# A first preparation reordered, two sort keys, the shared gate applied at the sum, a shifted weight load and halved stores

### What is the reference?

```python
def ffn(h):                                     # h: tokens x 256, normed
    shared = (silu(h @ sg.T) * (h @ su.T)) @ sd.T
    shared = sigmoid(h @ shared_expert_gate.T) * shared
    probs = softmax(h @ router.T)               # 64 experts
    top_vals, top_idx = top_k(probs, 8)
    top_vals = top_vals / sum(top_vals)
    for e in range(64):                         # comb: top_vals scattered to tokens x experts
        g, u = split(h @ gate_up[e].T)
        acc += (silu(g) * u) @ down[e].T * comb[:, e:e+1]
    return acc + shared

def attention(h):                               # linear attention, 16 heads of 16
    q = k = elu(h @ Wqk + bqk); v = silu(h @ Wv + bv); u = silu(h @ Wu + bu)
    out = q @ (k.T @ v)                         # by head
    return (u * layernorm(out) * g + b) @ Wo + bo
```

### What does the change do?

In the first preparation the norm statistics run two chunks ahead, TensorE routes chunk n+1 ahead of rank(n), and ScalarE copies the transposed chunk n+1 before the exponential of chunk n. The slot weights are read back out of two sorted keys in place of three, and normalised at the end. The shared expert's gate multiplies at the sum (four operations of 128x256) and no longer in a pass of its own with two 128x512 adds. The load of the odd experts' down weights becomes one contiguous DMA, shifted by 64 columns (all columns are loaded, 4 MB for 2 MB), and is issued behind the last store of normed tokens and the store of comb. Each block's result goes out in two stores of half the size.

```diff
@@ sync engine
             def store(f, q, par):
-                sp.wait_ge(ysa_ready, n + 1)
-                sp.wait_ge(ysb_ready, n + 1)
-                sp.dma_start(y_dram[bass.ds(b * BLK * P, BLK * P), :].rearrange("(t p) h -> p t h", p=P),
-                             ys[par].rearrange("p (t h) -> p t h", t=BLK)).then_inc(y_stored[par], 16)
+                for h, ready in enumerate((ysa_ready, ysb_ready)):
+                    sp.wait_ge(ready, n + 1)
+                    sp.dma_start(y_dram[bass.ds(b * BLK * P + h * 2 * P, 2 * P), :]
+                                 .rearrange("(t p) h -> p t h", p=P),
+                                 ys[par][:, h * 2 * H:(h + 1) * 2 * H].rearrange("p (t h) -> p t h", t=2)
+                                 ).then_inc(y_half_stored[2 * par + h], 16)
...
-            at_even = wd[I:P, :].rearrange("p (k u h two c) -> p k u h two c", k=KH, h=2, two=2, c=I)
-            odd = down[:, :].rearrange("p (k u h two c) -> p k u h two c", k=KH, h=2, two=2, c=I)
-            for k in range(KH):
-                for h in range(2):
-                    sp.dma_start(at_even[:, k, :, h, 0, :], odd[:, k, :, h, 1, :]).then_inc(odd_loaded, 16)
             store_xn(2 * NCH - 1)
             sp.wait_ge(comb_ready, 1)
             sp.dma_start(comb_dram, expo.rearrange("p j n -> p (j n)")).then_inc(comb_stored, 16)
+            sp.dma_start(wd[I:P, 0:E * H - I], down[:, I:E * H]).then_inc(odd_loaded, 16)
             experts(1)
@@ ScalarE, prepare
                 xT_out(0)
+                apply_first(1)
                 for n in range(NCH):
                     logits_out(n)
+                    if n + 1 < NCH:
+                        xT_out(n + 1)
                     exp(n)
-                    if n + 1 < NCH:
-                        apply_first(n + 1)
-                        xT_out(n + 1)
+                    if n + 2 < NCH:
+                        apply_first(n + 2)
                     sT_out(n)
@@ VectorE, router_weights
-                dve.wait_ge(weight_step, s0 + 4)
-                nc.vector.tensor_tensor(expo, repl, top_rec[:, :, None].broadcast_to([P, TT, E]), ALU.mult
-                                        ).then_inc(weight_step, 1)
-                dve.wait_ge(weight_step, s0 + 5)
-                nc.vector.tensor_scalar(wi, expo, float(1 << 15), None, ALU.mult).then_inc(weight_step, 1)
-                dve.wait_ge(weight_step, s0 + 6)
-                nc.vector.scalar_tensor_tensor(out=expo, in0=expo, scalar=float(1 << 15), in1=wi,
-                                               op0=ALU.mult, op1=ALU.subtract).then_inc(weight_step, 1)
-                nc.vector.tensor_tensor(repl, e17, wi, ALU.add).then_inc(weight_step, 1)
+                nc.vector.tensor_tensor(key_hi, e4, repl, ALU.add).then_inc(weight_step, 1)
...
+                nc.vector.tensor_tensor(expo, key_hi, e4, ALU.subtract).then_inc(weight_step, 1)
+                nc.vector.tensor_tensor(expo, repl, expo, ALU.subtract).then_inc(weight_step, 1)
@@ VectorE, slot_weights
-                for r, src in enumerate((e17, repl, key_lo)):
+                for r, src in enumerate((key_hi, key_lo)):
                     for j in range(TT):
                         nc.vector.max(keys[:, r, j * TOPK:(j + 1) * TOPK], src[:, j, :]).then_inc(v8_step, 1)
...
@@ VectorE, shared_gate and add_shared
-                nc.vector.tensor_tensor(act_s, act_s, sgate[:, 1, :, None].broadcast_to([P, TT, I]), ALU.mult
                                         ).then_inc(shared_gated, 1)
...
-                for h in range(2):
-                    nc.vector.tensor_tensor(flat(c, h), flat(c, h), sy_ps[h][:, :], ALU.add
-                                            ).then_inc(x_shared, 1)
+                for j in range(TT):
+                    xc = x[:, c * TT + j, :]
+                    nc.vector.scalar_tensor_tensor(out=xc, in0=sy_ps[j // 2][:, j % 2 * H:(j % 2 + 1) * H],
+                                                   scalar=sgate[:, 1, j:j + 1], in1=xc, op0=ALU.mult, op1=ALU.add
+                                                   ).then_inc(x_shared, 1)
@@ VectorE, prepare
                 ln_stats(0, 0)
+                ln_stats(1, 1)
                 for n in range(NCH):
-                    if n + 1 < NCH:
-                        if n == 1:
-                            dve.wait_ge(x_rest_loaded, 16)
-                        ln_stats(n + 1, n + 1)
                     router_top(n)
                     if n:
                         add_shared(n - 1, n - 1)
+                    if n + 2 < NCH:
+                        if n == 0:
+                            dve.wait_ge(x_rest_loaded, 16)
+                        ln_stats(n + 2, n + 2)
                     router_weights(n, n)
@@ TensorE, prepare
                 for n in range(NCH):
-                    rank(n, n)
                     if n + 1 < NCH:
                         transpose_x(n + 1)
+                        route(n + 1)
+                    rank(n, n)
                     shared_T(n)
-                    if n + 1 < NCH:
-                        route(n + 1)
                     shared_out(n)
```

More of the change, by code:

```diff
@@ L77, in macaron_kernel @@
         iota_hi = sb("iota_hi", [P, NT + 1], F16)
-        expert17 = sb("expert17", [P, E], F32)
+        expert4 = sb("expert4", [P, E], F32)
         tok_id = sb("tok_id", [P, TOKT], F32)
@@ L127, in macaron_kernel @@
         mask = [part(TT * E // 2).bitcast(F16).rearrange("p (j n) -> p j n", j=TT) for _ in range(2)]
-        e17 = part(TT * E).rearrange("p (j n) -> p j n", j=TT)
-        wi = part(TT * E).bitcast(I32).rearrange("p (j n) -> p j n", j=TT)
+        e4 = part(TT * E).rearrange("p (j n) -> p j n", j=TT)
+        key_hi = part(TT * E).rearrange("p (j n) -> p j n", j=TT)
         key_lo = part(TT * E).rearrange("p (j n) -> p j n", j=TT)
@@ L289, in macaron_kernel @@
         ysb_ready = sem("ysb_ready")
-        y_stored = [sem(f"y_stored{i}") for i in range(2)]
+        y_half_stored = [sem(f"y_half_stored{i}") for i in range(4)]
         yb_loaded = [sem(f"yb_loaded{i}") for i in range(YR[0])]
@@ L439, in _ @@
             sp.dma_start(comb_dram, expo.rearrange("p j n -> p (j n)")).then_inc(comb_stored, 16)
+            sp.dma_start(wd[I:P, 0:E * H - I], down[:, I:E * H]).then_inc(odd_loaded, 16)
             experts(1)
-            for par in range(2):
-                sp.wait_ge(y_stored[par], 16 * (NB_OF[0] + NB_OF[1]) // 2)
+            for h in range(4):
+                sp.wait_ge(y_half_stored[h], 16 * (NB_OF[0] + NB_OF[1]) // 2)
             for i in range(2):
@@ L522, in combine @@
             def combine(f):
-                for par in range(2):
-                    pool.wait_ge(y_stored[par], 16 * sum(NB_OF[0:f + 1]) // 2)
+                for h in range(4):
+                    pool.wait_ge(y_half_stored[h], 16 * sum(NB_OF[0:f + 1]) // 2)
                 ring = YR[f]
@@ L624, in ya_out @@
                 act_e.wait_ge(y_in_psum, 2 * n + 3)
-                act_e.wait_ge(y_stored[par], 16 * m)
+                act_e.wait_ge(y_half_stored[2 * par], 16 * m)
                 nc.scalar.activation(ys[par][:, 0:2 * H], y_ps[0][:, :], ACT.Copy).then_inc(ysa_ready, 1)
@@ L781, in _ @@
                                     ALU.mult, ALU.add).then_inc(consts16, 1)
-            nc.vector.tensor_scalar(expert17[:, :], pos_u[:, P + TOKT:P + TOKT + E], float(1 << 17), None, ALU.mult
+            nc.vector.tensor_scalar(expert4[:, :], pos_u[:, P + TOKT:P + TOKT + E], 4.0, None, ALU.mult
                                     ).then_inc(consts16, 1)
@@ L795, in router_top @@
                 dve.wait_ge(lgs_ready, 2 * n + 2)
-                dve.wait_ge(v8_step, 15 * n)
+                dve.wait_ge(v8_step, SORTS * n)
                 dve.wait_ge(w8_ready, n)
@@ L809, in router_top @@
                 nc.vector.tensor_tensor(mask[n % 2], lgs[:, :, 0:E], repl, ALU.not_equal).then_inc(mask_ready, 1)
-            STEPS = 9
+            STEPS = 8
             def router_weights(n, c):
@@ L817, in router_weights @@
                 nc.vector.tensor_tensor(repl, expo, mask[n % 2], ALU.mult).then_inc(weight_step, 1)
-                nc.vector.tensor_tensor(e17, mask[n % 2], expert17[:, None, :].broadcast_to([P, TT, E]),
+                nc.vector.tensor_tensor(e4, mask[n % 2], expert4[:, None, :].broadcast_to([P, TT, E]),
                                         ALU.mult).then_inc(weight_step, 1)
@@ L821, in router_weights @@
                 nc.vector.reduce_sum(top_sum[:, :], repl, AX_X).then_inc(weight_step, 1)
+                dve.wait_ge(weight_step, s0 + 2)
+                nc.vector.tensor_tensor(key_hi, e4, repl, ALU.add).then_inc(weight_step, 1)
                 dve.wait_ge(weight_step, s0 + 3)
@@ L824, in router_weights @@
                 dve.wait_ge(weight_step, s0 + 4)
-                nc.vector.tensor_tensor(expo, repl, top_rec[:, :, None].broadcast_to([P, TT, E]), ALU.mult
```

(53 more changed lines are left out.)

### What did one profiled run look like?

How to read it: one execution, slowest core, us unless ns; L and a number is a source line. 1 busy time by engine, 2 the same in 40 slices (tenths; PEclk the granted TensorE clock), 3 DMA queues, 4 the chain that set the end, 5 groups by cost and what they waited for, 6 DMA issues and landing times.

```text
span 1943.4 us, 30968 instructions
## 1 busy us (share of the span) xinstructions
PE 1514.4 (78%) x8322; PEld 1090.9 (56%) x8323; DVE 1078.0 (55%) x3272; ACT 667.7 (34%) x1328; POOL 1063.3 (55%) x1139
## 2 busy tenths in 40 slices
PE   5868699999999323566667763879999999898880
PEld 5643388888888202243444441368888888444440
DVE  5889644444444445467776655934344443566664
ACT  3429544444444111233333324924444444000000
POOL 2100277777777477777730000067777774777776
PEclk8769899999999656788888866989999999899995
DMA  6600166666666433333310073046666665444334
GB/s 254 174 12 1 38 198 200 207 202 205 205 203 205 128 104 104 105 112 109 111 52 11 23 248 69 1 143 206 203 203 202 208 201 179 123 121 116 116 116 126
DMA packets 154565, 269.35 MB, mean 139 GB/s; under 512 B 29111, under 2 KB 116090, under 8 KB 153213
## 3 DMA queue, kind: packets, MB, share of 16 engines
q0 software_dynamic: 52224, 142.68, 25.2%
q1 hardware_dynamic: 102268, 125.86, 20.9%
HBM read 176.05 MB, written 92.41 MB: 138 GB/s over the span
## 4 chain that ended last, share of the span: by engine, by line
PE 53%; DVE 21%; issue 8%; POOL 8%; DMA 6%; ACT 2%; SPq 2%; DVEq 0%; POOLq 0%; ACTq 0%
PE bank L1467 15%; PE bank L1448 14%; PE bank L1429 7%; DVE work L987 6%; PE bank L1458 4%; POOL wd L531 4%; DMA work<-y_dram,pos_u 4%; POOL work L531 3%; PE bank L1346 3%; PE bank L1524 2%; DVE x L1074 2%; DVE work L990 2%; PE bank L1564 2%; SPq L436 2%; DVE o_st L1114 1%
## 5 line engine op out<-in xcount | busy, mean ns | idle before, releaser
L517 POOL DMA_INDIRECT work<-xn_dram,idx x608 | 574.9, 946 | 601.0 <-DVE idx L1020 397.4
L531 POOL DMA_INDIRECT wd<-y_dram,pos_u x256 | 258.0, 1008 | 97.8 <-issue 63.1
L1467 PE MATMUL bank<-wd,work 64*128 x1216 | 302.7, 389 | 2.2 <-ACT work L621 1.8
L1448 PE MATMUL bank<-wgu,work 128*128 x2432 | 300.0, 277 | 2.2 <-DVE work L1026 1.9
L1448 PEld LDWEIGHTS bank<-wgu,work 128*128 128x128 f32 x2432 | 286.6, 194 | 3.6 <-issue 3.6
L531 POOL DMA_INDIRECT work<-y_dram,pos_u x224 | 213.6, 954 | 87.7 <-issue 54.5
L1033 DVE SCALAR_TENSOR_TENSOR work<-work,bank 128x256 f32<-128x256 f32 x152 | 64.0, 421 | 334.6 <-ACT work L616 334.6
L1467 PEld LDWEIGHTS bank<-wd,work 64*128 64x128 f32 x1216 | 215.3, 186 | 54.2 <-issue 27.6
L1429 PE MATMUL bank<-ident,work 128*128 128x128 f32 x1216 | 160.0, 275 | 23.4 <-DMA work<-xn_dram,idx 23.4
L1041 DVE COPY work<-bank 128x512 f32<-128x512 f32 x152 | 105.1, 691 | 127.4 <-PE bank L1467 127.4
L1524 PE MATMUL bank<-wgu 128*128 128x512 f32 x128 | 79.2, 751 | 116.1 <-DVE wgu L1207 114.2
(11 more groups left out here) (195 smaller groups left out, 1884.5 us busy)
## 6 DMA issues: line engine op xcount, KB each, us to landing
y_dram<-work SPq DMA_DIRECT2D x152, 512.0 KB, 3.3
wgu<-in_gate_up SPq DMA_DIRECT2D x8, 2048.0 KB, 10.3
work<-xn_dram,idx POOLq DMA_INDIRECT x608, 3.8
xn_dram<-work SPq DMA_DIRECT2D x16, 512.0 KB, 3.2
wd<-in_down SPq DMA_DIRECT2D x4, 2048.0 KB, 24.0
wd<-y_dram,pos_u POOLq DMA_INDIRECT x256, 2.8
result<-x SPq DMA_DIRECT2D x8, 512.0 KB, 3.3
work<-y_dram,pos_u POOLq DMA_INDIRECT x224, 2.8
```

Source lines behind the costliest of these rows:

```text
L517: nc.gpsimd.indirect_dma_start(out=xg[t % RING], out_offset=None, in_=xn_dram, in_offset=bass.IndirectOffsetOnAxis(ap=idx[:, t:t + 1], axis=0)
L531: nc.gpsimd.indirect_dma_start(out=yb[f][i % ring], out_offset=None, in_=y_dram, in_offset=bass.IndirectOffsetOnAxis(ap=pos_u[:, at_col:at ...
L1448: i = nc.tensor.matmul(gu_ps[par][:, t * P:(t + 1) * P], eT[par][:, k, t * P:(t + 1) * P], wgu4[:, k, bass.DynSlice(e, 2, step=2), :], sta ...
L1467: i = nc.tensor.matmul(y_ps[t // 2][:, (t % 2) * H:(t % 2 + 1) * H], aT[par][0:I, t * P:(t + 1) * P], wd4[0:I, :, bass.DynSlice(e, 2, step ...
```

### How long did it take before?

| what | value |
|---|---|
| median of 3 runs | 1943.73 us |
| the profiled execution | 1945.44 us, span 1943.4 us |
| busy | PE 78%, DVE 55%, POOL 55%, ACT 34% |
| granted TensorE clock, first three fortieths of the span | 0.8, 0.7, 0.6 |
| first preparation | to about 131 us; from 33.99 us on the chain reaches the top-8 (L799) every 13.7 to 14.0 us |
| VectorE there, one operation of 128x256 | 0.42 us, the next starts 0.33 to 0.34 us after it |
| VectorE there, by group | keys' MAX8 (L857) x96 12.9 us; add of the shared product (L910) x16 10.2 us; shared gate's multiply (L904) x8 3.4 us; integer part (L828) x8 2.4 us |
| scalar_tensor_tensor 128x256 with an operand in a bank (L1033) | 0.421 us each |
| router product L1346, 16 matmuls | 3.8 to 4.7 us in the first preparation, 2.62 us at 1088 us |
| DMA at 1117 to 1166 us (fortieth 24) | 248 GB/s; in the next 69 GB/s |

### Did it help?

Faster: a run takes 0.68% less time than it did.

The changed kernel takes 1931.15 us (median of 4 runs, 1927.57 to 1932.79), beside 1943.82 us for the kernel before on the same chip: ratio 0.9932, 95% interval 0.9915 to 0.995, so 12.7 us less where 24 were forecast. Its profiled execution took 1932.79 us, span 1931.0 us.

A forecast was written before the change was run, and what follows sets the result against it. It took TensorE to bound the expert blocks and, by its order, the first preparation, and the queued store to bound the gap. Savings of 14 + 8 + 1 + 1 = 24 us gave 1920 us, range 1906 to 1932 us.

The forecast's parts named there:

- its largest term: The wait before the second positions, the surest term: 14 us less of the 24 us forecast.
- The gap: Before the second positions: last store of normed tokens lands near 1171 us in place of 1185, 14 us less.
- The first preparation: Opening stage before the first positions: period falls from 13.7 to 12.8 us a chunk, with a shorter last chunk, 8 us less.
- the term by term sum of that chain: First preparation, TensorE: rank, shared transpose, shared product, transposes, route and two exposed ScalarE copies give 13.1 us, taken as 12.8.
- the term of 1.99 us for the shared product: First preparation, TensorE's chain: the shared product was counted at 1.99 us a chunk, read from the kernel before.
- VectorE's shorter work: First preparation: VectorE's own work shrinks by about 0.5 us a chunk; by VectorE alone the period would be 12 us.
- Attention: Attention stage: router weights get shorter and the sum longer, both on the chain, 1 us less.
- Half stores: Expert blocks: half stores let the last block of either layer land about 0.5 us sooner, 1 us less in all.
- The strongest way to the other side: Counter-case: no gain in the gap, preparation period 14.5 us, half stores costing 0.05 us per block: about 1950 us; slower 0.02.

### Why was the prediction right in direction and range, and missed half of the gain?

**Main cause.** The measured 12.7 us come from one edit: the last store of normed tokens no longer stands behind the load of the odd experts' weights on the sync engine's queue, so the second positions start 43.8 us after the reload's first issue in place of 57.1. With that edit alone the kernel took 1932.27 us beside 1944.61. The rest of the change came to nothing as a whole (1931.15 us with it, 1932.27 without). In the first preparation the new order lowered TensorE's granted clock and cost 9.7 us, where the shorter VectorE work had given 5.2 us; that left the preparation 4.5 us longer than with the moved load as the only edit (134.8 for 130.3 us). The stretches behind it are 4 us shorter in sum (1.0 + 0.8 + 2.2), no more than traces of the same code differ by (up to 4.3 us).

The measured 1931.15 us lies 0.9 us inside the upper end of the forecast range of 1906 to 1932 us. The range held because its largest term did; with the preparation off by 11.4 us, it was a near thing.

**The gap, 14 us forecast: held.** The forecast said that the reload ahead of the store is bound by bytes, about 320 GB/s, and would be in at 1168 us with the store landing at 1171. Measured were 13.3 us; the store landed at 1174.1 us (issued at 1140.59, 33.5 us to landing), in a kernel whose reload began 2.5 us later. The rate is a mean of two: 433 GB/s for the loads over 128 partitions and 211 GB/s over 64. The forecast did not divide the place of the load from its contiguous form; with the four scattered loads put back at the new place the kernel took 1930.82 us, so the place brings it. One reading was off without touching the sum: the 31.44 us that the forecast gave to issuing the scattered load are only the part before VectorE's last step ended. The four issues took 46.09 us, and 14 us of them lie in the further 21.87 us that the forecast put down to the store's landing.

**The first preparation, 8 us less forecast: wrong, it became 3.4 us longer.** The forecast saw rightly that TensorE's order becomes the chain, with two copies of ScalarE exposed (0.69 and 0.68 us). The step that failed is the term by term sum of that chain, 13.1 us a chunk (12.8 taken), out of durations read in the old order. Those durations belong to the clock that the old order had at each product. In the new order the shared product takes 3.78 us for 1.99 in seven of eight chunks, and the route 4.5 to 5.5 us for 4.01 in five of seven. Over the whole preparation the shared product grew from 17.7 to 28.4 us and the route only from 34.0 to 35.1 us, so the term of 1.99 us for the shared product is the one that was mis-sized most. With 1.79 and 1.49 us added the sum is 16.4 us; the shared transposes give back 0.46 (0.60 for 1.06), and that is 15.9 us, beside 15.7 measured in the chunk from 64.33 to 80.05 us. The granted clock of the same 14 us went from 0.76 to 0.62, and from 34 to 117 us from 0.75 to 0.69. TensorE's two levels are 1.2 and 2.4 GHz. The shared product takes 3.78 us wholly at the lower (granted clock 0.50, at the end of the preparation) and 1.99 us wholly at the higher (1.00, with extra products). The route takes 5.50 us where the clock is low and 2.81 us where it is high, so the 4.01 us that the forecast added were a mixture that the new order did not have to keep.

That it is the clock and not the length of TensorE's chain as such shows in two places. One chunk of the changed kernel itself, in the same order, ran with the shared product at 1.99 us and the route at 2.89 us, and had a period of 12.0 us. And where TensorE had extra products in both waits, the same order with 26.1 us more work ended the preparation 9.4 us sooner (125.4 for 134.8 us), and the kernel took 1923.11 us. With the old order put back, and all else of the change kept, it ended at 125.1 us and the kernel took 1922.19 us. The Trainium skill (TensorE: Matmul & The Clock Gate, the section on what is actually happening) says that the throttled state is the default and that activity releases it; the traces agree in part: 0.50 where TensorE was busy for 0.82 of 10 us (1170 to 1180 us of the changed kernel), 1.00 in a stretch where it was busy all 14 us with the extra products, but 0.63 in a later stretch where it was busy all 14 us too. Why the clock falls at the shared product in most chunks and not in all is open; the fast chunk had the same wait of 0.68 us ahead of it.

**VectorE's shorter work, 0.5 us a chunk forecast: held, and hidden.** With the old order put back the preparation is 5.2 us shorter than with the moved load as the only edit (125.1 for 130.3 us), 0.65 us a chunk. In the changed kernel VectorE waits 17.7 us for the rank instead.

**Attention, 1 us less: open.** The stretch before the reload is 0.9 us shorter, but kernels with the same code in it spread from 992.6 to 996.9 us.

**Half stores, 0.5 us at the end of either layer: not shown.** GpSimd's wait for the last store before it gathers the results was 20.1 and 21.2 us at the end of the first layer in the two kernels with whole stores, and 19.0 to 20.5 us in the four with half stores; in the second layer 19.7 and 20.8 us, and 18.9 to 19.6 us. That points the way that was forecast, but the ranges overlap in the first layer, and no run changed the stores alone.

**The strongest way to the other side** had three parts: no gain in the gap, a longer period of 14.5 us in the preparation, and half stores that cost 0.05 us in each of 152 blocks. The second came true (14.7 us on average over the five periods from the second shared product to the seventh, 15.7 us in one of them); the first did not, and it was worth the whole gain; of the third nothing shows, as the last stretch was 756.8 us for 758.4. Its sum was off as well: 0.8 us in eight chunks and 7.6 us for the stores on top of 1943.7 us are about 1958 us, or 1957 with the gain in attention, and not 1950.

### What carries over to other kernels?

When TensorE's operations are reordered, their old durations are not terms of the new sum where its clock moves between levels. Take each operation's duration at either level from rows (here 1.99 and 3.78 us for the shared product, 2.81 and 5.50 us for the route) and add up the chain both ways: the two sums bound the period, and a forecast between them is a guess about the clock. On a queue that works in order, a small store that gates the next stage goes ahead of a load that is needed only later; whether that load was scattered or contiguous made no difference here (1930.82 and 1931.15 us). Shorter work on an engine gives nothing while the chain waits for another one: VectorE's 0.65 us a chunk showed with the old order and was hidden behind TensorE in the new one.

### What did the runs show of the hardware that was not expected?

- Two orders with nearly the same busy time had different clocks: before, TensorE was busy 11.80 of 14 us at a granted clock of 0.76; after, 12.63 us at 0.62. Here the longer busy time comes with the low clock and does not keep it up.
- Adding 26.1 us of throwaway products shortened a 134.8 us stage by 9.4 us, but they did not hold the clock at every chunk: 1.00 in one stretch of 14 us and 0.63 two stretches later, with TensorE busy all 14 us in both. What decided between the two is not settled by these runs.
- Issuing four loads of 512 KB in 256-byte pieces kept the sync queue for 46.09 us in the kernel before, with a reload in progress, and for 24.68 us when it began later in that reload; the contiguous load of 4080 KB took 0.47 us to issue.
- The reload ran at 433 GB/s for the loads over 128 partitions and at 211 GB/s for those over 64. Nothing was varied to show what sets the two rates.
